# Position copies over pairs of PSUM banks, one opening load, smaller clears, and a new order of the engines' steps

## What was changed

A `px` step now fills two neighbouring banks with four position groups and ScalarE copies them out in one instruction: 6 steps per quad instead of 12, two pairs in turn instead of three banks. The first quad's samples and the small constants that the front needs form one tensor, loaded in two halves; the row tables in it are four times narrower and are broadcast when read. The selectors are built partly by ScalarE. Other loads are reordered. GpSimd clears only the pad columns and rows of `Z`, `SC` and `TH` instead of the whole tiles. The step lists of TensorE, ScalarE and VectorE are new, with other places for `warm`, `tok` and the first unit's steps (those of ScalarE and VectorE are cut here); the banks of `dense`, `conv` and `flg` move.

```diff
 PXB = KP
-BCN = PXB + KP // 2
+XG = K // 4
+BCN = XG + KP // 4
...
 
+OPENING = [("wof", KP * 32), ("boff", 1), ("less_hi", 1), ("less_mid", 1), ("row_neg", 1), ("tapsel", 2 * K), ("selm", 128),
+           ("rowbase", W), ("rowband", W)]
+OPEN = sum(n for _name, n in OPENING)
 PACKS = {
-    "first": [("wof", KP * 32), ("boff", 1), ("less_hi", 1), ("less_mid", 1), ("row_neg", 1)],
-    "place": [("selm", 128), ("rowbase", QT), ("rowband", QT), ("tapsel", 2 * K), ("sharesel", E), ("row_all", BANDS)],
     "mats": [("ident", RT), ("fold", S), ("own_half", 2 * H), ("wdef", KP * D), ("bdef", 1), ("cls", 1), ("peT", S),
              ("center", 128), ("wq", 128), ("wk", 128), ("wvT", 128), ("w1qT", H), ("w1kT", H), ("b1h", 1), ("gwT", E), ("tri", E * E), ("fb1", 9),
-             ("b2col", 1), ("sb2", 1), ("w2blk", KG * 32), ("b2rows", D)],
+             ("b2col", 1), ("sb2", 1), ("w2blk", KG * 32), ("b2rows", D),
+             ("sharesel", E), ("row_all", BANDS)],
...
 ORDER = {
     "tensor": (
-        "warm8 conv0 warm2 place0 warm2 conv1 warm2 place1 px0.0 px0.1 px0.2 px0.3 px0.4 conv2 px0.5 px0.6 px0.7 place2 px0.8 "
-        "px0.9 px0.10 px0.11 dense0.0 px1.0 px1.1 dense0.1 px1.2 px1.3 px1.4 px1.5 px1.6 conv3 px1.7 dense0.2 px1.8 "
-        "dense0.3 px1.9 px1.10 place3 px1.11 dense1.0 px2.0 px2.1 dense1.1 px2.2 px2.3 px2.4 px2.5 px2.6 dense1.2 px2.7 px2.8 "
-        "dense1.3 setup px2.9 px2.10 px2.11 tok0 px3.0 px3.1 px3.2 dense2.0 px3.3 cena0 px3.4 dense2.1 px3.5 px3.6 "
-        "dense2.2 px3.7 px3.8 vara0 px3.9 dense2.3 px3.10 px3.11 dense3.0 hid0 dense3.1 dense3.2 hsc0 spra0 dense3.3 ypart0 "
-        "flg sco0 tok1 est0.0 val0 est0.1 cena1 vara1 hid1 turn0 av0 hsc1 spra1 cenb0 ypart1 varb0 sco1 gate0 est1.0 val1 "
-        "est1.1 sprb0 up0.0 up0.1 up0.2 down0.0 turn1 up0.3 bias0 av1 cb0.0 up0.4 cb0.1 up0.5 cenb1 cb0.2 cb0.3 down0.1 up0.6 "
-        "varb1 gate1 down0.2 cb0.4 up0.7 down0.3 cb0.5 up0.8 down0.4 cb0.6 down0.5 sprb1 cb0.7 down0.6 down0.7 up1.0 up1.1 "
-        "down0.8 up1.2 up1.3 cb1.0 cb1.1 cb1.2 down1.0 up1.4 up1.5 cb1.3 cb1.4 bias1 up1.6 up1.7 down1.1 up1.8 cb1.5 down1.2 "
-        "cb1.6 down1.3 down1.4 cb1.7 down1.5 down1.6 down1.7 down1.8 "
+        "warm1 warm5 warm11 conv0 warm3 place0 warm1 warm1 conv1 place1 px0.0 px0.1 warm2 px0.2 px0.3 px0.4 conv2 px0.5 px1.0 "
+        "dense0.0 dense0.1 place2 px1.1 px1.2 dense0.2 px1.3 conv3 px1.4 px1.5 dense0.3 px2.0 px2.1 place3 setup px2.2 px2.3 "
+        "dense1.0 dense1.1 px2.4 dense1.2 dense1.3 px2.5 px3.0 tok0 px3.1 px3.2 cena0 dense2.0 vara0 dense2.1 hid0 dense2.2 "
+        "px3.3 hsc0 spra0 px3.4 dense2.3 px3.5 ypart0 dense3.0 dense3.1 sco0 est0.0 dense3.2 dense3.3 est0.1 tok1 val0 cena1 "
+        "warm1 turn0 vara1 av0 warm1 hid1 cenb0 hsc1 warm2 spra1 varb0 gate0 warm1 ypart1 warm4 sco1 est1.0 sprb0 est1.1 up0.0 "
+        "up0.1 flg val1 up0.2 up0.3 down0.0 up0.4 turn1 up0.5 cb0.0 cb0.1 cb0.2 av1 cb0.3 cb0.4 bias0 up0.6 cenb1 down0.1 up0.7 "
+        "gate1 cb0.5 varb1 down0.2 down0.3 up0.8 cb0.6 down0.4 down0.5 sprb1 cb0.7 down0.6 down0.7 up1.0 up1.1 down0.8 up1.2 "
+        "cb1.0 cb1.1 up1.3 up1.4 down1.0 cb1.2 up1.5 up1.6 down1.1 cb1.3 up1.7 cb1.4 cb1.5 cb1.6 bias1 down1.2 down1.3 up1.8 "
+        "down1.4 down1.5 cb1.7 down1.6 down1.7 down1.8 "
...
+    "sync": (
+        "turned1 bands0 turned2 turned3 load0 bands1 bands3 load1 bands2 "
...
-        bank = [ctx.enter_context(nc.psum_tensor(f"bank{i}", [128, 512], fp32)) for i in range(8)]
-        BCB, DNB, OFFB, SUMB = (0, 1, 2), (3, 4), 5, 5
+        pair = [ctx.enter_context(nc.psum_tensor(f"pair{i}", [128, 1024], fp32)) for i in range(4)]
+        bank = [pair[i // 2][:, 512 * (i % 2):512 * (i % 2) + 512] for i in range(8)]
+        BCB, DNB, OFFB, SUMB = (0, 1, 2), (4, 5), 7, 5
...
+            half = OPEN + KP * QT // 2
+            sp.dma_start(opening_room[:, 0:half], opening[:, 0:half]).then_inc(opening_in, 16)
+            sp.dma_start(opening_room[:, half:], opening[:, half:]).then_inc(rest_in, 16)
+            stages = {"turned": load_turned, "bands": load_bands, "load": load_pack}
+            run(ORDER["sync"], stages)
...
-                for t in (cwT[u], PT[u], Z[u], SC[u]):
-                    pool.memset(t[:, :, :], 0.0).then_inc(zeroed, 1)
-            pool.memset(TH[:, :, :], 0.0).then_inc(zeroed, 1)
+                for t in (cwT[u][:, :, :], PT[u][:, :, :], Z[u][:, :, S:64], SC[u][:, :, S:64]):
+                    pool.memset(t, 0.0).then_inc(zeroed, 1)
+            pool.memset(TH[:, S:2 * KH, :], 0.0).then_inc(zeroed, 1)
+            pool.memset(TH[:, 0:S, S:QP], 0.0).then_inc(zeroed, 1)
...
-            act.wait_ge(first_in, 16)
+            act.wait_ge(opening_in, 16)
+            act.activation(pos_sel[:, K // 2:K, :], cs["tapsel"][:, K // 2:K].unsqueeze(2).broadcast_to([128, K // 2, 128]),
+                           ACT.Copy).then_inc(wy_sel_ready, 1)
+            act.activation(wy_sel[:, :, :].rearrange("p q (h c) -> p (q h) c", h=2),
+                           cs["tapsel"][:, K:2 * K].unsqueeze(2).broadcast_to([128, K, C]), ACT.Copy).then_inc(wy_sel_ready, 1)
...
-                act.wait_ge(place_in, 16)
+                act.wait_ge(mats_in, 16)
...
-                src = bank[BCB[n % 3]][:, 0:2 * QT].rearrange("p (t n) -> p t n", t=2)
-                if i < PXB:
+                src = pair[n % 2][:, :].rearrange("p (k c) -> p k c", k=2)[:, :, 0:2 * QT]
+                if i < XG:
                     if i == 0:
                         wait(act, dense_full, QB * (z - 1))
-                    act.activation(HT[z % 2][:, 2 * i:2 * i + 2, :], src, ACT.Abs, bias=cs["row_neg"]).then_inc(bc_read, 1)
+                    dst = HT[z % 2][:, 4 * i:4 * i + 4, :].rearrange("p (k t) n -> p k (t n)", k=2)
+                    act.activation(dst, src, ACT.Abs, bias=cs["row_neg"]).then_inc(bc_read, 1)
                 else:
-                    q = 2 * (i - PXB)
-                    act.activation(WY[z][:, q:q + 2, :], src, ACT.Abs).then_inc(bc_read, 1)
+                    q = 4 * (i - XG)
+                    dst = WY[z][:, q:q + 4, :].rearrange("p (k t) n -> p k (t n)", k=2)
+                    act.activation(dst, src, ACT.Abs).then_inc(bc_read, 1)
...
-            dve.wait_ge(place_in, 16)
-            dve.tensor_copy(pos_sel[:, :, :], cs["tapsel"][:, 0:K].unsqueeze(2).broadcast_to([128, K, 128])).then_inc(
+            dve.wait_ge(opening_in, 16)
+            dve.tensor_copy(pos_sel[:, 0:K // 2, :], cs["tapsel"][:, 0:K // 2].unsqueeze(2).broadcast_to([128, K // 2, 128])).then_inc(
                 pos_sel_ready, 1)
...
-                r, t = rows[z], local[z % 2]
-                dve.scalar_tensor_tensor(r[:, :], bank[OFFB][:, PLACE:PLACE + QT], cs["boff"], cs["rowbase"], ALU.add, ALU.add).then_inc(
-                    rows_ready, 1)
+                r, hi, t = (x[:, :].rearrange("p (b w) -> p b w", w=W) for x in (rows[z], part_hi, local[z % 2]))
+                rowbase, rowband = (cs[name].unsqueeze(1).broadcast_to([128, QB, W]) for name in ("rowbase", "rowband"))
+                placed = bank[OFFB][:, PLACE:PLACE + QT].rearrange("p (b w) -> p b w", w=W)
+                dve.scalar_tensor_tensor(r, placed, cs["boff"], rowbase, ALU.add, ALU.add).then_inc(rows_ready, 1)
                 dve.wait_ge(rows_ready, z + 1)
                 wait(dve, far_ready, z - 1)
-                dve.tensor_tensor(part_hi[:, :], r[:, :], cs["rowband"], ALU.subtract).then_inc(local_ready, 1)
-                dve.tensor_tensor(t[:, :], r[:, :], cs["rowband"], ALU.subtract).then_inc(local_ready, 1)
+                dve.tensor_tensor(hi, r, rowband, ALU.subtract).then_inc(local_ready, 1)
+                dve.tensor_tensor(t, r, rowband, ALU.subtract).then_inc(local_ready, 1)
                 dve.wait_ge(local_ready, 2 * z + 2)
                 wait(dve, bc_full, BCN * (z - 1))
-                split(t[:, :], parts3[z % 2][:, :]).then_inc(split_ready, 1)
...
             def conv(z):
...
-                pe.wait_ge(first_in, 16)
                 pe.wait_ge(xt_in[z], 16)
                 offset_bank_free()
                 gone["conv"] += 1
                 for r in range(2):
+                    if r and z == 0:
+                        pe.wait_ge(rest_in, 16)
                     for g in range(NG):
                         q = NG * r + g
                         mm = pe.matmul(bank[OFFB][32 * g:32 * g + 32, 0:QT], wof[:, q, :], XT[z % 2][:, q, :],
...
             def place(z):
-                pe.wait_ge(place_in, 16)
...
                 if i == 0:
                     pe.wait_ge(split_ready, z + 1)
                     pe.wait_ge(pos_sel_ready, 1)
-                    pe.wait_ge(wy_sel_ready, 1)
-                wait(pe, bc_read, n - 2)
-                for t in range(2):
-                    sel = pos_sel[:, 2 * i + t, :] if i < PXB else wy_sel[:, 2 * (i - PXB) + t, :]
```

(99 more changed lines are left out.)

## What the kernel has to compute

```python
off = einsum('bwkc,ock->bow', xr, w_off) + b_off        # 32 offsets per window
px  = base + off[:, 1::2];  wy = max(0, 1 - abs(off[:, 0::2]))
val = wy * ((1 - frac) * x[floor(px)] + frac * x[floor(px) + 1])
h = concat(cls, einsum('bckw,dck->bwd', val, w_def) + b_def) + pe
z = layernorm(h)
est = einsum('bqkh,h->bqk', tanh(hq + hk + b1), W2) + b2
h = h + softmax(scores(z) + est) @ V
z = layernorm(h)
h = h + sum_e combine_e * (relu(z @ w1_e + b1_e) @ w2_e + b2_e) + shared(z)
```

## Where the time went without the edit

| what | value |
|---|---|
| time | 132.32 us, median of 3 runs (131.41 to 132.98) |
| the profiled execution's own time | 131.02 us |
| its span, slowest core | 129.1 us (cores 122.8 to 129.1) |
| TensorE busy | 107.6 us, 83% |
| VectorE, ScalarE, GpSimd busy | 69.6, 49.5, 22.5 us |
| chain that ended last | TensorE 72%, issue 8%, VectorE 7%, DMA 5%, ScalarE 5% |
| mean granted TensorE clock by core | 0.919 to 0.972 |
| loads | 9.37 MB read, most of it in the first 33 us |

### Profiler output for the unedited kernel

How to read it: one execution, slowest core, us unless ns; L and a number is a source line. 1 busy time by engine, 2 the same in 40 slices (tenths; PEclk the granted TensorE clock), 3 DMA queues, 4 the chain that set the end, 5 groups by cost and what they waited for, 6 DMA issues and landing times.

```text
span 129.1 us, 3202 instructions; the slowest of 8 cores (122.8 to 129.1 us)
## 1 busy us (share of the span) xinstructions
PE 107.6 (83%) x1112; PEld 75.6 (59%) x1112; DVE 69.6 (54%) x169; ACT 49.5 (38%) x104; POOL 22.5 (17%) x38
## 2 busy tenths in 40 slices
PE   5649878798599999999599735999479999999970
PEld 5527545576389567887366435578237675655530
DVE  0007697977935206667902562476983648870540
ACT  4003287846452209830530421075063623336200
POOL 7930664803600000020000030011000030000000
PEclk9999999999855699999999996579999999999999
DMA  1999999999200000000000000000000000010001
GB/s 35 255 242 293 309 328 334 317 339 348 117 5 0 0 5 0 5 3 5 0 3 0 5 0 0 0 0 5 0 0 0 0 10 0 0 60 0 3 8 62
DMA packets 2035, 9.99 MB, mean 77 GB/s; under 512 B 224, under 2 KB 608, under 8 KB 1760
## 3 DMA queue, kind: packets, MB, share of 16 engines
q1 hardware_dynamic: 2016, 9.75, 24.0%
HBM read 9.37 MB, written 0.39 MB: 76 GB/s over the span
## 4 chain that ended last, share of the span: by engine, by line
PE 72%; issue 8%; DVE 7%; DMA 5%; ACT 5%; DVEq 0%; SPq 0%; ACTq 0%
PE bank L821 11%; PE bank L1014 9%; PE bank L858 9%; PE bank L989 8%; PE bank L805 8%; DMA c_first<-in_first 5%; PE bank L784 3%; PE bank L970 2%; ACT HT L406 2%; PE bank L898 2%; PE bank L1001 2%; PE bank L918 2%; PE bank L881 2%; PE bank L954 2%; PE bank L934 2%
## 5 line engine op out<-in xcount | busy, mean ns | idle before, releaser
L406 ACT ACTIVATE HT<-bank,c_first 128x368 f32<-128x368 f32 x32 | 16.1, 568 | 12.4 <-PE bank L805 12.3
L821 PE MATMUL bank<-HT,XB 128*64 128x56 f32 (+1 forms) x448 | 17.8, 234 | 1.8 <-issue 1.5
L821 PEld LDWEIGHTS bank<-HT,XB 128*64 128x64 f32 x448 | 15.9, 148 | 4.9 <-issue 4.1
L368 POOL TENSOR_TENSOR ry<-var,minus_half 94x4 f32<-94x4 f32 x4 | 4.0, 1008 | 66.7 <-DVE var L591 66.7
L989 PE MATMUL bank<-Z,c_experts 128*128 128x376 f32 x36 | 13.7, 486 | 1.9 <-DVE Z L644 1.3
L1014 PE MATMUL bank<-mixed,c_experts 128*128 128x376 f32 x36 | 13.6, 481 | 0.0
L487 ACT ACTIVATE hidden<-bank,c_mats 128x376 f32<-128x376 f32 x16 | 9.2, 572 | 10.5 <-PE bank L989 8.3
L747 DVE TENSOR_TENSOR mixed<-hidden,bank 128x376 f32<-128x376 f32 x16 | 8.5, 541 | 7.0 <-ACT hidden L487 3.6
L538 DVE TENSOR_TENSOR VT<-bank,WY 128x368 f32<-128x368 f32 x16 | 8.5, 539 | 6.2 <-PE bank L821 5.7
L858 PE MATMUL bank<-VT,c_mats 128*128 128x368 f32 x32 | 11.8, 526 | 0.0
L989 PEld LDWEIGHTS bank<-Z,c_experts 128*128 128x128 f32 x36 | 6.5, 189 | 6.6 <-issue 4.3
(11 more groups left out here) (126 smaller groups left out, 160.6 us busy)
## 6 DMA issues: line engine op xcount, KB each, us to landing
XB<-in_banded SPq DMA_DIRECT2D x4, 896.0 KB, 12.6
XT<-in_turned SPq DMA_DIRECT2D x4, 736.0 KB, 7.8
c_experts<-in_experts SPq DMA_DIRECT2D x1, 1152.0 KB, 18.3
c_mats<-in_mats SPq DMA_DIRECT2D x1, 1065.0 KB, 11.9
out<-h SPq DMA_DIRECT2D x2, 188.0 KB, 2.3
c_place<-in_place SPq DMA_DIRECT2D x1, 271.5 KB, 7.6
c_first<-in_first SPq DMA_DIRECT2D x1, 130.0 KB, 6.6
```

The source lines that it names most:

```text
L406: act.activation(HT[z % 2][:, 2 * i:2 * i + 2, :], src, ACT.Abs, bias=cs["row_neg"]).then_inc(bc_read, 1)
L821: mm = pe.matmul(dst, XB[z][:, b, j, :], HT[z % 2][:, KP * h:KP * h + KP, W * b + w0:W * b + w1], start=True, stop=True, skip_group_check= ...
```

## On the chip

Faster: a run takes 12.4% less time than it did.

The kernel after takes 115.5 us (median of 4 runs, 115.32 to 115.99) against 132.18 us: 0.8762 of the time before, 95% interval 0.8708 to 0.8815. The profiled execution took 115.32 us, its cores spanned 111.5 to 113.6 us (122.8 to 129.1 before), and their mean granted clock was 0.985 to 1.000.

A forecast was written before the change was run, and what follows sets the result against it. It took TensorE, busy for 107.6 of 129.1 us and carrying most of the chain of waits, to bound the kernel. Sum: 132.3 - 1.5 (opening) - 1 (copies) - 1.5 (gaps) - 2 (slow stretch) = 126.3 us, range 122 to 130.5.

The forecast's parts named there:

- the whole middle: TensorE's idle at 30 to 35 and 75 to 80 us and the 0.50 clock after each: 1.5 plus 2 us.
- gaps filled by the new order: Unit 0's normalization and attention between the second unit's dense products, warming matmuls in the softmax wait: 1.5 us.
- a shorter slow stretch: After the idle gaps TensorE spends less time at its 1.2 GHz level (granted clock 0.50): 2 us, not all of it.
- Opening: First convolution, at 8.39 us after two loads, starts near 7 us with smaller loads; ScalarE's selectors cost some: 1.5 us.
- Position copies: ScalarE's 736-column copies take about 0.8 us against 1.1 for two; four replace eight before the first dense product: 1 us.
- Clears: Smaller clears end sooner on GpSimd, but nothing on the path waits for them: 0.
- The way to the other side: Two buffers, not three: TensorE waits for ScalarE every position group, clock falls 5 to 10 us; near 134 us.

## Review

### Why the prediction was wrong

It forecast 126.3 us (122 to 130.5) and the kernel takes 115.5: the direction was right, the size by far too small.

**The main cause, mis-sized: the first unit's softmax now runs under the second unit's token matmuls.** The prediction saw TensorE idle for 3.4 us between 75 and 80 us and then run at the lower clock (0.50); for the whole middle it allowed 1.5 us from gaps filled by the new order and 2 us from a shorter slow stretch. From the end of the second unit's token matmuls to the first expert matmul the cores took 23.0 to 23.7 us before and 14.2 after (one of them 15.8), so this one stretch is worth 9 us of the 12.5 that the median core gains. Both terms were too small. TensorE's idle time in the stretch fell by 5.4 us, from 6.0 to 0.6. Its busy time fell from 17.5 to 13.5 us: 3.5 us by the higher clock (with warming matmuls added to the old order, its own work there took 13.9 us at full clock) and 3.4 us because two batches of attention estimates and the second unit's value matmuls now stand outside the stretch, less 3.0 us for the warming matmuls.

The prediction asked what could fill the wait. But the whole chain behind the wait could start earlier: the old lists put the second unit's token matmuls (5.2 us) ahead of the first unit's attention estimates, and VectorE's addition to those tokens ahead of the softmax, although the softmax needs neither. With the token matmuls put back ahead of the second batch of estimates and that addition ahead of the softmax, and nothing else, the kernel took 123.06 us.

**Order and clock are not two terms to be added.** The length of that stretch:

| median over the cores, us | old order | new order |
|---|---|---|
| without the warming there | 23.5 | 17.6 on the kernel before, 18.7 on the one after |
| with warming | 22.4 | 14.2 |

Under the old order, with 26 warming matmuls in TensorE's waits, full clock saves 1.1 us net (2.2 less what the warming itself delays), since TensorE waits for VectorE and ScalarE. Under the new order TensorE is busy for 13.5 of 14.2 us, its own small steps make up most of the chain, and the nine warming matmuls are worth 4.5 us of the stretch; without them the profiled execution took 120.5 us against 115.3. The prediction priced the clock at 2 us, by the old order. The Trainium skill, "TensorE: Matmul & The Clock Gate", section "Loop structure matters more than you think", says that the loop nest decides whether matmuls stay warm; here the order of the lists did not decide it alone, as the new order without warming fell to 0.50 to 0.72 in some 5 us of the stretch on every core, and with warming it was granted 1.00 throughout on seven of eight.

**Opening, 1.5 us forecast.** The step that failed is its basis, that the first convolution starts when its load lands, read from one core. There it started at 8.39 us, and at 7.16 on the profiled core after. Over all eight cores it starts at 6.2 to 9.1 us before and at 6.8 to 8.2 after, with medians of 7.4 both times: the median core's did not move. The load does land earlier (5.1 to 7.7 us; before, the later of the two loads landed at 6.0 to 8.8), but on seven of eight cores TensorE was then still in its opening warming matmuls, seventeen where eight had stood, which end at 6.9 to 8.3 us, and the convolution follows them without a wait. With the loads and clears of before put back the first dense product started 0.6 us later and the first token matmuls 0.1 us later; the profiled execution took 116.7 us and the fastest 115.7, against 115.3 for both, which leaves loads and clears together anywhere between nothing and 1.4 us.

**Position copies, 1 us forecast, the rest "little".** The size of a copy was about right (879 ns, 0.8 us estimated) and so was the first microsecond: with single banks the first dense product starts 0.9 us later. That the later copies lie beside TensorE's work was the step that failed. With single banks put back into the kernel after, the first token matmuls start 2.9 us later and the profiled execution took 3.5 us more. TensorE's position matmuls then wait 3.4 to 3.5 us for ScalarE's copies, against 0.9 to 1.2 with pairs, and between 20 and 34 us it completes 207 to 233 matmuls, against 254 to 278. In the kernel before, whose order the prediction read, that wait was only 1.2 to 1.5 us. So part of the pairs' worth may come from the new order; pairs in the old order were not run.

**Clears, nothing forecast.** GpSimd ends them at 4.5 instead of 7.5 us and no wait for the clears that shrank shows in either trace. They were undone only together with the loads, so that they bring nothing is argued from the trace.

**The way to the other side, two pairs that starve TensorE where three banks did not, did not come about.** On the profiled core TensorE's position matmuls wait 1.2 us in all for ScalarE with two pairs, and 1.5 us with three banks before.

**What stays open.** The metric is the slowest core, and before it stood 3.4 us above the median (129.1 against 125.7). Three of eight cores had fallen to 0.50 to 0.66 in 35 to 40 us; none does after. Of 24 core records with the old front 10 show a lower clock between 30 and 45 us, of 40 with the new front 2; with single banks it is 1 core of 8, with the old loads none. Between 5 and 20 us six of eight cores had a lower clock before and one after; over the same records it is 14 of 24 and 4 of 40. Neither the pairs nor the loads explain this, as undoing either hardly brings it back; the new order and warming of the front were not tried by themselves. Of the 4.5 us gained by the first token matmuls, undoing the pairs takes back 2.9; the remaining 1.6 are not taken apart.

### What to carry to other kernels

Where an engine waits, look for the independent work that stands ahead of the waiting chain in some engine's list, here 5.2 us of matmuls and the addition behind them, and move the start of the chain ahead of it on every engine, before filling the wait. Warming matmuls paid where TensorE's own steps made the chain (4.5 us of a stretch here) and hardly at all where it waited for others (1 us), where they even delayed the work behind them by 1.3 us. Read the points of a timeline on all cores before pricing a start, and look at what else stands ahead of it in the list: the first convolution lay between 6.2 and 9.1 us in one execution, and earlier loads did not move its median.

### What the runs showed that was not expected

The clock also fell where TensorE hardly idled. In the kernel after without its nine warming matmuls, core 1 was granted 1.00 until 66 us and 0.50 from 67 us, after a stretch (60 to 65 us) recorded as busy for 4.57 of 5. TensorE on that core, from the first unit's transposes on:

```profile
62.92 0.42 PE L971 MATMUL pair<-c_mats,SC 47*128 47x47 f32 x4
63.69 0.80 PE L895 MATMUL pair<-mean,XT 128*94 128x1 f32 x8 [0.35 <-ACT XT L444]
64.50 1.10 PE L978 MATMUL pair<-PT,V 128*128 128x94 f32 x8
65.53 0.55 PE L914 MATMUL pair<-XT,w1pad 128*32 128x47 f32 x32
66.51 1.52 PE L886 MATMUL pair<-h,c_mats 128*128 128x376 f32 x2 [0.44 <-DVE h L703]
```

The longest wait in these rows is 0.44 us, and still the last one runs at the 1.2 GHz level: `L886` takes 1.52 us for what took 0.87 in the kernel after. On core 5 the granted clock was 0.92 in 60 to 65 us and 0.50 in 65 to 70, and no wait from 40 us up to the fall was longer than 0.35 us. With the 1, 1, 2, 1 and 4 warming matmuls among these steps the clock stayed at 1.00 on seven of eight cores.
